# Turning the rounded rows of a quantised feed-forward stage as 16-bit lower words, with GpSimd rounding part of each row

**Trace summary.** How to read it: one execution, slowest core, us unless ns; L and a number is a source line. 1 busy time by engine, 2 the same in 40 slices (tenths; PEclk the granted TensorE clock), 3 DMA queues, 4 the chain that set the end, 5 groups by cost and what they waited for, 6 DMA issues and landing times.

```text
span 859.6 us, 22513 instructions
## 1 busy us (share of the span) xinstructions
PE 838.4 (98%) x6864; PEld 712.1 (83%) x6879; DVE 581.4 (68%) x2143; ACT 657.3 (76%) x1866; POOL 451.4 (53%) x888
## 2 busy tenths in 40 slices
PE   7999999999999999999999999999999999799997
PEld 7888889888998899888988887666799988477775
DVE  4665666666666666566666767664677775888884
ACT  4877887778777787778777867756466667899996
POOL 3655355555545535545555553344477774566652
PEclk9999999999999999999999999999999999999999
DMA  7510110011011011011003020000122220011111
GB/s 214 137 51 2 49 49 18 31 49 49 0 49 49 0 49 49 0 49 49 24 0 124 5 96 2 1 1 1 41 78 76 74 61 20 2 38 38 39 38 50
DMA packets 31687, 37.53 MB, mean 44 GB/s; under 512 B 6032, under 2 KB 22544, under 8 KB 31632
## 3 DMA queue, kind: packets, MB, share of 16 engines
q1 hardware_dynamic: 31344, 36.85, 13.3%
q10 hardware_dynamic: 288, 0.00, 0.0%
HBM read 24.26 MB, written 12.58 MB: 43 GB/s over the span
## 4 chain that ended last, share of the span: by engine, by line
PE 89%; DVE 4%; ACT 3%; issue 2%; DMA 1%; POOL 0%; SPq 0%; DVEq 0%; POOLq 0%; ACTq 0%
PE banks L1324 11%; PE banks L1351 11%; PE banks L1366 11%; PE banks L1304 10%; PE banks L1337 10%; PE banks L1543 5%; PE banks L1600 5%; PE banks L1416 3%; PE banks L1641 3%; PE banks L1628 3%; PE banks L1698 2%; PE banks L1532 2%; PE banks L1243 2%; PE banks L1270 2%; PE banks L1403 2%
## 5 line engine op out<-in xcount | busy, mean ns | idle before, releaser
L550 POOL TENSOR_SCALAR probs<-probs,rowinv 128x128 f32<-128x128 f32 x256 | 97.3, 380 | 157.8 <-DVE rowinv L977 156.5
L734 ACT ACTIVATE probs<-probs,negmax 128x256 f32<-128x256 f32 x256 | 127.8, 499 | 0.0
L551 POOL TENSOR_SCALAR probs<-probs,rowinv 128x256 f32<-128x256 f32 x256 | 124.1, 485 | 0.0
L971 DVE CUSTOM_DVE_ANT_0 probs<-banks,mask 128x256 f32<-128x256 f32 x256 | 107.4, 419 | 0.0
L1337 PE MATMUL banks<-ident,probs 128*128 128x128 f32 x768 | 106.4, 274 | 0.8 <-DVE probsT L981 0.8
L732 ACT ACTIVATE probs<-probs,negmax 128x128 f32<-128x128 f32 x256 | 100.8, 394 | 2.6 <-DVE negmax L971 2.6
L977 DVE RECIPROCAL rowinv<-rowsum 128x4 f32<-128x4 f32 x128 | 22.4, 175 | 118.8 <-ACT probs L734 118.7
L1324 PE MATMUL banks<-k_sb,q_sb 64*128 64x256 f32 (+1 forms) x1024 | 101.0, 337 | 1.4 <-ACT v_sb L718 1.0
L1324 PEld LDWEIGHTS banks<-k_sb,q_sb 64*128 64x128 f32 x1024 | 85.2, 187 | 16.1 <-issue 11.8
L1351 PE MATMUL banks<-probsT,v_sb 128*64 128x256 f32 (+1 forms) x1024 | 97.3, 332 | 0.0
L1337 PEld LDWEIGHTS banks<-ident,probs 128*128 128x128 f32 x768 | 87.2, 141 | 3.1 <-POOL probs L551 2.2
(11 more groups left out here) (241 smaller groups left out, 2347.6 us busy)
## 6 DMA issues: line engine op xcount, KB each, us to landing
x_all<-in_x_dram SPq DMA_DIRECT2D x16, 256.0 KB, 3.0
ctx_sb<-in_ctx_dram SPq DMA_DIRECT2D x16, 256.0 KB, 3.1
ctx_turned_high<-cTH SPq DMA_DIRECT2D x16, 256.0 KB, 2.0
ctx_turned_low<-cTL SPq DMA_DIRECT2D x16, 256.0 KB, 2.2
acH<-ctx_turned_high SPq DMA_DIRECT2D x16, 256.0 KB, 2.6
acL<-ctx_turned_low SPq DMA_DIRECT2D x16, 256.0 KB, 2.9
out_dram<-x_all SPq DMA_DIRECT2D x16, 256.0 KB, 2.1
raw<-in_L_xattn_W_q_dram SPq DMA_DIRECT2D x2, 512.0 KB, 5.2
```

The costliest lines, as they stand in the source:

```text
L550: pool.tensor_scalar(probs[:, r, 0:P], probs[:, r, 0:P], rowinv[:, r, 0:1], 1.0, ALU.mult, ALU.mult)
L551: pool.tensor_scalar(probs[:, r, P:BLK], probs[:, r, P:BLK], rowinv[:, r, 1:2], 1.0, ALU.mult, ALU.mult).then_inc(norm_done, 1)
L734: act.activation(probs[:, r, P:BLK], probs[:, r, P:BLK], ACT.Exp, bias=negmax[:, r, 1:2], scale=-1.0, accum_out=rowsum[:, r, 1:2]).then_in ...
L971: dve.tensor_tensor_reduce(probs[:, r, P:BLK], second, mask[:, :], -1.0, -MASKED * 10, ALU.add, ALU.min, negmax[:, r, 1:2]).then_inc(max_d ...
```

**Timings so far.**

| | before |
|---|---|
| median of 3 runs | 860.91 us (860.38 to 861.25) |
| the profiled execution | 861.35 us, span 859.6 us |
| granted TensorE clock over the span | 1.00 |
| busy, 780 to 800 us: PE, DVE, ACT, POOL | 19.84, 17.84, 19.23, 12.77 of 20.00 us |
| busy, 820 to 840 us: PE, DVE, ACT, POOL | 19.90, 17.11, 19.48, 10.92 of 20.00 us |
| first scale of a gated row, start | 735.17 us |
| last scale of a gated row, start | 849.50 us |

**Task.**

```python
def _act_quant(x):
    scale = 127.0 / jnp.clip(jnp.max(jnp.abs(x), axis=-1, keepdims=True), 1e-05)
    return jnp.clip(jnp.round(x * scale), -128.0, 127.0) / scale

def _bitlinear(x, w):                       # _weight_quant: round(w / mean|w|), clipped to -1..1
    return jnp.einsum('bsi,oi->bso', _act_quant(x), _weight_quant(w))

# x = x + tanh(g_ffn[1]) * ffn(_layernorm(x))
gate = jax.nn.silu(_bitlinear(x, w_gate))   # 256 -> 1024
up = _bitlinear(x, w_up)                    # 256 -> 1024
return _bitlinear(gate * up, w_down)        # 1024 -> 256
```

**Patch.** Rounding now adds 1.5 * 2^23 + 0x4300 (17152) in fp32, so that the lower 16 bits of each sum hold 17152 plus the rounded integer. TensorE turns those lower words as bf16 (a view with a stride of two words, with a bf16 identity and into a bf16 view of one bank), and ScalarE reads the turned words as int16 and subtracts 17152. The rounding of zh is divided: ScalarE takes columns 0 to 639, GpSimd columns 640 to 1023, in its step between the rounding of x and the de-scaling factors. Besides, VectorE's last attention residual moves behind its step4(-1), ScalarE's load of the silu table and its row squares of the last batches move, and GpSimd takes the row scales in five groups of batches rather than two.

```diff
+SHIFT = float(0x4300)
+I16 = mybir.dt.int16
-        xq_bank, g_banks, u_banks, hT_banks, d_bank = bank[0], banks[:, 3:5, :], banks[:, 5:7, :], banks[:, 1:3, :], bank[7]
+        xq_bank, g_banks, u_banks, hT_bank, d_bank = bank[0], banks[:, 3:5, :], banks[:, 5:7, :], bank[1], bank[7]
+        HP = 640
+        def lower(row, j):
+            return row[:, j * P:(j + 1) * P].bitcast(BF16).rearrange("p (c two) -> p c two", two=2)[:, :, 0]
+        def shifted(bank_, n):
+            return bank_[:, :].bitcast(I16)[:, 0:n].rearrange("p (k n) -> p k n", n=P)
...
 # GpSimd
-                groups = (0, NB // 2)
+                groups = (0, NB // 2, NB - 6, NB - 4, NB - 2)
-                    if last(b0, k, 4):
-                        row_scales(0)
+                    for g in range(3):
+                        if last(b0, k, 4 - g):
+                            row_scales(g)
 def step4(i):
-                    if i == 4:
-                        row_scales(1)
+                    if i == 3:
+                        row_scales(3)
+                    if i == 8:
+                        row_scales(4)
...
-                        pool.tensor_scalar(zxn[:, n % 4, :], zxn[:, n % 4, :], of_x(zsc2, n), ROUND, ALU.mult, ALU.add).then_inc(z_xq, 1)
+                        pool.tensor_scalar(zxn[:, n % 4, :], zxn[:, n % 4, :], of_x(zsc2, n), ROUND + SHIFT, ALU.mult, ALU.add).then_inc(z_xq, 1)
+                    if tile(i):
+                        pool.wait_ge(z_sc, nth(i + 4))
+                        pool.sem_inc(pool_goes, 1)
+                        pool.tensor_scalar(zh[:, i % 3, HP:FF], zh[:, i % 3, HP:FF], of_h(zsc2, i), ROUND + SHIFT, ALU.mult, ALU.add).then_inc(z_hq2, 1)
...
-                pool.memset(rnd[:, :], ROUND).then_inc(t_rnd, 1)
+                pool.memset(rnd[:, :], ROUND + SHIFT).then_inc(t_rnd, 1)
 # ScalarE
-                        act.activation(zxT[:, n % 2, :, :], xq_bank[:, 0:D].rearrange("p (k n) -> p k n", k=KD), ACT.Copy,
-                                       bias=-ROUND).then_inc(z_xTs, 1)
+                        act.activation(zxT[:, n % 2, :, :], shifted(xq_bank, D), ACT.Copy, bias=-SHIFT).then_inc(z_xTs, 1)
-                        act.activation(zhT[:, n % 2, :, :], chunks(hT_banks), ACT.Copy, bias=-ROUND).then_inc(z_hTs, 1)
+                        act.activation(zhT[:, n % 2, :, :], shifted(hT_bank, FF), ACT.Copy, bias=-SHIFT).then_inc(z_hTs, 1)
-                        act.activation(zh[:, n % 3, :], zh[:, n % 3, :], ACT.Identity, scale=of_h(zsc2, n), bias=rnd[:, 0:1]).then_inc(z_hq, 1)
+                        act.activation(zh[:, n % 3, 0:HP], zh[:, n % 3, 0:HP], ACT.Identity, scale=of_h(zsc2, n), bias=rnd[:, 0:1]).then_inc(z_hq, 1)
-                    if i == 1:
-                        row_squares(NB - 1)
+                    if i in (-1, 1):
+                        row_squares(NB - 2 + (i + 1) // 2)
 def step3(b0, k):
+                    if last(b0, k, 1):
+                        act.activation(warm[:, :], gates[:, 0:1], ACT.Silu)
+                        act.wait_ge(t_rnd, 1)
-                    if inside(b0, k, NB) and b >= 1:
+                    if inside(b0, k, NB - 1) and b >= 1:
                         row_squares(b - 1)
-                    if last(b0, k, 2):
-                        act.activation(warm[:, :], gates[:, 0:1], ACT.Silu)
-                        act.wait_ge(t_rnd, 1)
 # VectorE
+                            dve.wait_ge(z_hq2, nth(i))
...
-                    if inside(b0, k - 1, NB):
-                        dve.wait_ge(m_bias, nth(b))
...
+                    if inside(b0, k - 1, NB - 1):
+                        residual3(b)
-                loop4(step4, -1)
+                step4(-1)
+                residual3(NB)
+                loop4(step4, 0)
 # TensorE
-                            m = pe.transpose(xq_bank[:, j * P:(j + 1) * P], zxn[:, n % 4, j * P:(j + 1) * P], ident[:, :])
+                            m = pe.transpose(xq_bank[:, :].bitcast(BF16)[:, j * P:(j + 1) * P], lower(zxn[:, n % 4, :], j), ident16[:, :])
+                        pe.wait_ge(z_hq2, nth(n + 1))
-                            m = pe.transpose(hT_banks[:, j // 4, (j % 4) * P:(j % 4 + 1) * P], zh[:, n % 3, j * P:(j + 1) * P], ident[:, :])
+                            m = pe.transpose(hT_bank[:, :].bitcast(BF16)[:, j * P:(j + 1) * P], lower(zh[:, n % 3, :], j), ident16[:, :])
```

More of the change, by code:

```diff
@@ L279, in flamingo @@
             "z_xT", "z_xTs", "z_g", "z_u", "z_silu", "z_h", "z_hmax", "z_hdq"))
-        z_hq, z_hT, z_hTs, z_d, z_res = (counted(n) for n in ("z_hq", "z_hT", "z_hTs", "z_d", "z_res"))
+        z_hq, z_hT, z_hTs, z_d, z_res, z_hq2 = (counted(n) for n in ("z_hq", "z_hT", "z_hTs", "z_d", "z_res", "z_hq2"))
         later_credits = list(credits)
@@ L404, in of_h @@
             return t[:, (n + 1) % 2, 1:2]
-        def chunks(bank2):
-            return bank2.rearrange("p h (k n) -> p (h k) n", n=P)
         p4.close()
@@ L669, in step4 @@
                         pool.sem_inc(pool_goes, 1)
-                        pool.tensor_scalar(zxn[:, n % 4, :], zxn[:, n % 4, :], of_x(zsc2, n), ROUND, ALU.mult, ALU.add).then_inc(z_xq, 1)
+                        pool.tensor_scalar(zxn[:, n % 4, :], zxn[:, n % 4, :], of_x(zsc2, n), ROUND + SHIFT, ALU.mult, ALU.add).then_inc(z_xq, 1)
[3 more added lines that the diff above has]
+                        pool.tensor_scalar(zh[:, i % 3, HP:FF], zh[:, i % 3, HP:FF], of_h(zsc2, i), ROUND + SHIFT, ALU.mult, ALU.add).then_inc(z_hq2, 1)
+                    if tile(n):
                         pool.wait_ge(z_h2, nth(n - 2))
@@ L1197, in step4, with residual3 @@
                         dve.reciprocal(zsc2[:, i % 2, cols], zdq2[:, i % 2, cols]).then_inc(z_sc, 1)
+                def residual3(b):
+                    dve.wait_ge(m_bias, nth(b))
+                    dve.wait_ge(a_o, nth(TB * b))
+                    dve.wait_ge(a_inv, nth(b))
+                    for t in range(TB):
+                        dve.scalar_tensor_tensor(out=x_all[:, (b - 1) * TB + t, :], in0=o_b[:, t * D:(t + 1) * D], scalar=ainv[:, t:t + 1],
+                                                 in1=x_all[:, (b - 1) * TB + t, :], op0=ALU.mult, op1=ALU.add,
+                                                 accum_out=zsum[:, (b - 1) * TB + t:(b - 1) * TB + t + 1]).then_inc(a_res, 1)
                 def step3(b0, k):
```

**Outcome.** New time over old: 0.9924, so faster.

The changed kernel takes 853.98 us (853.79 to 854.64, 4 runs) against 860.86 us (860.38 to 861.25, 4 runs) before: ratio 0.9924, 95% interval 0.9908 to 0.9940, so 6.9 us faster. The prediction was 855.1 us, 852.3 to 858.6 us. The profiled execution took 854.64 us with a span of 852.4 us, at the upper end of the four; its span is 7.2 us shorter than that of the profiled execution before.

A forecast was written before the change was run, and what follows sets the result against it. TensorE and ScalarE were taken as saturated, with VectorE the bound after the change. VectorE's waits (3 us), lost overlap (1 us), entry (1 us) and end (0.8 us) sum to 5.8 us: 855.1 us, range 852.3 to 858.6 us.

The forecast's parts named there:

- GpSimd's share: In the last stage, GpSimd takes on an estimated 0.6 us a tile and, having waited about 1.1 us, holds it.
- VectorE as the bound behind TensorE: In the last stage, VectorE's step without a residual runs 3.43 us without waits; its unchanged work becomes the bound.
- The 16-bit turns: In the last stage, ten turns a tile at 0.056 rather than 0.114 us give TensorE back some 0.58 us.
- ScalarE as a second saturated engine: In the last stage, ScalarE is almost never idle; rounding 640 rather than 1024 columns saves about 0.4 of 1.25 us.
- The way to a slower time: GpSimd's part takes 1.3 us, its serial step passes 3.75 us and delays VectorE's row maximum: 864 us; slower 0.09.
- VectorE's waits up to the last scale: In the last stage, VectorE's waits are gained: 3 us, and about 1 us of overlap lost around them.
- the entry: Start of the last stage: the first gated tile fills VectorE's 3.29 us before the last attention residual, about 1 us.
- the end: End of the last stage: the last rounding and turns are shorter, about 0.8 us.

**Why the prediction was right.**

**The main cause: TensorE, turning in fp32, had set the mean step of 3.69 us; VectorE sets it now, at 3.56 us.** The change made the kernel 6.9 us faster (860.86 to 853.98 us). With GpSimd's share and the new order, but with the turns put back to fp32, it took 858.62 us: 4.6 us of the gain go with the turns. In that kernel TensorE was busy 60.00 of 60 us, VectorE waited 3.0 us for the up product as in the kernel before, and the steps, without and with a residual, took 3.42 and 3.96 us. With 16-bit turns they take 3.42 and 3.70 us, and VectorE waits for no other engine's product. Some 1.7 of the 4.6 us lie in the last three steps, in which VectorE has no row maximum of x to take: they took 10.85 us with fp32 turns and 9.14 us with 16-bit ones.

**VectorE as the bound behind TensorE: right.** The prediction read from the trace before that a VectorE step of 3.43 us already ran without a wait, so that 0.5 us saved on TensorE's side would bring only VectorE's waits. A step without a residual indeed stayed at 3.42 us. That VectorE is the bound was shown by taking work from it alone: with the maximum of a gated row over half its columns the kernel took 843.94 us, 10.0 us less, and the step fell from 3.56 to 3.17 us. No share of busy time says so: in the changed kernel VectorE is busy 18.11 of 20 us and TensorE 19.01 us.

**The 16-bit turns: right in size.** They were taken at 0.056 us each from other bf16 turns in the trace; eight loads take 0.48 us in the changed kernel against 0.91 us in fp32, with 98 ns for one load against 141 ns. Taking every second 16-bit word cost next to nothing: eight packed bf16 loads of the weights' turns take 0.45 to 0.46 us in the same trace, and one of them 98 ns too. The Trainium skill, page "TensorE: Matmul & The Clock Gate", section "Weight-path perf modes — Fast Weight Load (FWL) and DoubleRow", says that the fast load applies to 128 weights of a type other than fp32, with packed or strided columns. By that rule a load of strided bf16 words costs what a packed one does, and the trace agrees (98 and 98 ns, fp32 141 ns), though its rows don't tell which of the two operands is loaded.

**ScalarE as a second saturated engine: only half right.** The prediction took ScalarE for as full as TensorE and its relief for 0.4 us a tile; the rounding of 640 rather than 1024 columns took 0.92 rather than 1.25 us, 0.33 us less. With 16-bit turns and all the rounding left on ScalarE the kernel took 855.39 us, 1.4 us more than with GpSimd's share. ScalarE was busy 59.92 of 60 us there, and VectorE still ran steps of 3.43 and 3.69 us without a wait. So ScalarE was full but just fast enough; GpSimd's share pays at the ends of the stage, where VectorE otherwise waits for ScalarE's silu (0.30 us in an early step behind the row squares, 0.36 us in the last step) and where the last rounding is 0.3 us longer.

**GpSimd's share: right in size.** It was estimated at 0.6 us and takes 589 ns. The way to a slower time, a serial step of GpSimd beyond 3.75 us, didn't come about in the steady steps: over some 25 tiles it waits 13.3 us in all for VectorE's scales ahead of rounding x, where it had waited 29.5 us. The Trainium skill, page "GPSIMD Engine Reference", section "1. Specifications", says that GpSimd's access to SBUF is shared with VectorE, with contention for VectorE's two-port modes and for two SBUF inputs. VectorE's product of gate and up, its longest instruction in this stage, reads one of its inputs from PSUM, so it isn't a case of two SBUF inputs; it takes 1276 ns after and 1279 ns before, and no contention shows.

**The terms of the sum.** The prediction had 4.0 us for VectorE's waits up to the last scale (3 us of waits and 1 us of overlap lost around them), 1.0 us for the entry and 0.8 us for the end. The traces show 5.55, 1.05 and 0.42 us. The term that was mis-sized is the first, by what it left out: one wait of VectorE for GpSimd's power over 16 columns of row scales, which the change cuts to groups of 4 columns. That one step fell from 4.81 to 3.69 us, 1.12 us. The rest gave 4.4 us, close to the 4.0 us, but not evenly: 1.7 us of it came in the last three steps, where 1.5 us of the 3 us of waits had stood. With the two old groups put back, the changed kernel took 856.07 us, 2.1 us more, and VectorE waited 1.88 us at that place rather than the 0.9 us of the kernel before; 0.56 us of the difference is GpSimd's way from the power to the row, which is longer by its share of the rounding (0.59 us). So the small groups seem to be worth more beside the share than by themselves; by themselves they were not run. The end was over-sized: the last rounding is 0.3 us shorter, but the down products and residuals, which the change leaves alone, follow each other there. By the profiled spans the sum of 5.8 us is 1.4 us short of the 7.2 us gained: 1.1 us is the term left out, 0.2 us lies ahead of the changed stage, and the two smaller errors, 0.4 us too little and 0.4 us too much, nearly cancel.

**The entry: right.** The prediction put the first gated tile where VectorE had waited 3.29 us for its last attention residual, for about 1 us. With the old order of VectorE and ScalarE put back the kernel took 855.40 us; the wait was back (3.28 us), the first full step began 0.87 us later, and no later step gave it back. What ScalarE's part of the order is worth by itself isn't shown. Since VectorE is the bound from there on, what it does in the time it would wait is kept.

The four losses from undoing one part each (1.4, 4.6, 1.4 and 2.1 us) add up to 9.5 us, more than the 6.9 us gained, so the parts aren't independent; the groups and the share are the one pair for which a wait of VectorE suggests why.

**What to carry to other kernels.**

Before pricing relief for the busiest engine, find the engine whose steps already run without a wait: its step time, not the busiest engine's saving, bounds what is gained. Price the last steps by themselves: with less work left for that engine, its waits were longest there. Integers that were rounded by adding a large constant could be turned as 16-bit words in about half the time of fp32 (0.48 against 0.91 us for eight). When a helper engine is given more work, look at its rare long instructions too: one of 2.9 us held VectorE up for 0.9 us, and for 1.9 us once the helper did more.

**What was not expected of the hardware.**

GpSimd's power took 2.91 us for 16 columns in this stage (3.22 us ahead of it) and 1.01 to 1.03 us for 4, so between these two sizes a column costs about 0.16 us, where its multiply-add takes 589 ns for 384 columns and 483 ns for 256. ScalarE's copy of a turned row takes 1018 ns from int16 words in one PSUM bank and 1026 ns from fp32 in two, so the narrower words bring next to nothing there.
